# Two graph layers on eight cores: residuals summed in PSUM by TensorE, biases folded into W_O, norms read from PSUM, loads and orders anew

### Which function is being tuned?

```python
# x (32, 256, 128) f32, adj (32, 256, 256) int32 of 0 and 1; H = 8 heads of 16
def _L0_gnn_ref(src, adj_matrix, ...):
    q = (src @ Wq + bq) by heads; k = (src @ Wk + bk) by heads
    attn = softmax(q k^T / sqrt(dh), axis=-1)
    for r in range(4):
        v_r = src @ Wv[r] + bv[r]
        out = out + einsum('bhij,bhjd->bhid', attn * (adj_matrix == r), v_r)
    x = _ln(src + out @ Wo + bo, g1, beta1)
    ff = gelu(x @ W1 + b1) @ W2 + b2
    return _ln(x + ff, g2, beta2)

def _gat(h, adj, W, a, out_features):
    Wh = h @ W
    e = leaky_relu(Wh @ a[:out_features] + (Wh @ a[out_features:])^T, 0.2)
    return softmax(where(adj > 0, e, NEG), axis=1) @ Wh

def _L1_gnn_ref(x, adj, ...):
    h = _gat(_gat(x, adj, W1, a1), adj, W2, a2)
    h = _layernorm(x + h, g_ln1, b_ln1)
    return _layernorm(h + relu(h @ w_ff1 + b_ff1) @ w_ff2 + b_ff2, g_ln2, b_ln2)
```

### What does the change do?

- Residuals: PE transposes the residual's input (x, the turned feed-forward input, the hop input) into the bank of the sum ahead of the products, so the sums hold the residual; the additions on GpSimd and DVE go. Norms read PSUM and not an SBUF copy.
- Value biases are no longer added to the values. Columns of ones in the padded values (32 columns per head in both terms) carry the sums of the probabilities and of the masked ones, and two small products put the biases of values and output into W_O. Biases of the feed-forward outputs go into the turned inputs, and are taken off the hidden biases again.
- Hop scores: ACT makes 0.2 times the front part, and DVE makes the leaky maximum from that and PSUM in one operation.
- Loads: one queue (SyncE), x of batch 0 with W_Q, W_K and the columns as one transfer; x by tokens and most of the broadcast rows are no longer loaded.
- Warm-up: 44 bf16 products instead of 8 fp32 ones.
- Orders and banks are new on every engine: scores of whole rows of heads over all eight banks, all four batches' attention ahead of the first feed-forward; separate buffers per batch for denominators and mixed values; K of batches 1 to 3 is kept by ACT.

```diff
-                sp.dma_start(x_t[:, 0, :], a["x_t"][:, 0:N]).then_inc(x_in[0], 16)
-                sp.dma_start(w_qk[:], a["w_qk"]).then_inc(wqk_in, 16)
-                sp.dma_start(cols[:], a["cols"]).then_inc(cols_in, 16)
-                sp.dma_start(x_t[:, 1:B, :], a["x_t"][:, N:B * N].rearrange("d (b i) -> d b i", i=N)).then_inc(x_in[1], 16)
-                sp.dma_start(wv[:, 0:R, :], a["w_v"].rearrange("p (r d) -> p r d", r=R)).then_inc(wv_in, 16)
+                sp.dma_start(first[:], a["first"]).then_inc(first_in, 16)
+                sp.dma_start(x_rest[:], a["x_rest"]).then_inc(x_in, 16)
+                sp.dma_start(wv[:, 0:2, :], a["w_v"][:, 0:2 * D].rearrange("p (r d) -> p r d", r=2)).then_inc(wv_in, 16)
+                for b in range(B):
+                    sp.dma_start(adj_in[:, b], a["adj_t"][:, b]).then_inc(adj_here[b], 16)
+                sp.dma_start(w_late[:, W_O:W_1], a["w_late"][:, W_O:W_1]).then_inc(late_in[0], 16)
+                sp.dma_start(w_late[:, W_1:W_F1], a["w_late"][:, W_1:W_F1]).then_inc(late_in[1], 16)
+                sp.dma_start(w_late[:, W_F1:W_END], a["w_late"][:, W_F1:W_END]).then_inc(late_in[2], 16)
+                sp.dma_start(rows[:], a["rows"].partition_broadcast(128)).then_inc(rows_in, 16)
+                sp.dma_start(wv[:, 2:R, :], a["w_v"][:, 2 * D:R * D].rearrange("p (r d) -> p r d", r=2)).then_inc(
+                    wv_more_in, 16)
                 sp.dma_start(bvb[:, 0:R, :], a["bv"].partition_broadcast(128)).then_inc(bv_in, 16)
-                sp.dma_start(w_late[:, W_O:W_1], a["w_late"][:, W_O:W_1]).then_inc(late_in[0], 16)
-                sp.dma_start(rows[:], a["rows"].partition_broadcast(128)).then_inc(rows_in, 16)
-                sp.dma_start(x_tok[:], a["x_tok"]).then_inc(xtok_in, 16)
-                sp.dma_start(w_late[:, W_1:W_END], a["w_late"][:, W_1:W_END]).then_inc(late_in[1], 16)
...
+                def spread_value_biases():
+
+                    pool.wait_ge(late_in[0], 16)
+                    nc.gpsimd.tensor_tensor(bv_diff[:], cols[:, COL_BV + 1:COL_BV + 2], cols[:, COL_BV:COL_BV + 1],
+                                            ALU.subtract).then_inc(bias_step, 1)
+                    pool.wait_ge(bias_step, 1)
+                    nc.gpsimd.tensor_scalar(bias_cols[:].rearrange("p n d -> p (n d)"), heads_01, bv_diff[:, 0:1], None,
+                                            ALU.mult).then_inc(bias_step, 1)
+                    pool.wait_ge(bias_step, 2)
+                    nc.gpsimd.tensor_copy(bias_cols[:, 0, DH:DH + 1], cols[:, COL_BV:COL_BV + 1]).then_inc(
+                        bias_cols_ready, 1)
...
-                spread_a(); bias_values(0); code(0); code(1); code(2); code(3); split_max(0); sum_rows(); hide(0)
-                bias_values(1); hide(1); hide(2); hide(3); bias_values(2); bias_values(3); residual(0, 0)
-                residual(1, 0); residual(2, 0); residual(3, 0); split_max(1); split_max(2); invert_std(0, 0)
-                residual(0, 1); split_max(3); invert_std(0, 1); invert_std(1, 0); residual(0, 2); residual(1, 1)
-                invert_std(2, 0); residual(2, 1); invert_std(1, 1); residual(1, 2); invert_std(3, 0); residual(3, 1)
-                invert_std(2, 1); residual(2, 2); invert_std(3, 1); residual(3, 2); invert_std(0, 2); residual(0, 3)
-                invert_std(1, 2); residual(1, 3); invert_std(2, 2); residual(2, 3); invert_std(0, 3)
-                invert_std(3, 2); residual(3, 3); invert_std(1, 3); invert_std(2, 3); invert_std(3, 3)
+                value_weights(); spread_value_biases(); split_max(0); split_max(1); spread_a(); code(0); code(1)
+                code(2); code(3); split_max(2); hide(0); hide(1); hide(2); hide(3); split_max(3); invert_std(0, 0)
+                invert_std(1, 0); invert_std(2, 0); invert_std(3, 0); invert_std(0, 1); invert_std(1, 1)
+                invert_std(2, 1); invert_std(3, 1); invert_std(0, 2); invert_std(1, 2); invert_std(2, 2)
+                invert_std(3, 2); invert_std(0, 3); invert_std(1, 3); invert_std(2, 3); invert_std(3, 3)
...
-                def edges(b, h):
-
-                    act.wait_ge(wh2_kept[h], b + 1)
+                def slant(b, h):
+
                     act.wait_ge(front_mm[h], b + 1)
-                    for c in range(NC):
-                        nc.scalar.activation(edge[b][:, c, :], bank[FRONT_BANK[h][b]][:, 0:N], ACT.Identity,
-                                             bias=wh2[b][:, c:c + 1]).then_inc(edge_ready[h], 1)
+                    nc.scalar.mul(slanted[b], bank[FRONT_BANK[h][b]][:, 0:N], SLOPE).then_inc(slanted_ready[h], 1)
...
-                def keep_busy(times):
+                def keep_busy(to, times):
 
                     for k in range(times):
-                        nc.tensor.matmul(MIX_BANK[:, 0:128], mean_w[:], mean_w[:], start=True, stop=True)
+                        nc.tensor.matmul(bank[to][:, 0:128], ones_b[:], ones_b[:], start=True, stop=True)
...
+                def fold_value_biases():
+
+                    pe.wait_ge(bias_cols_ready, 1)
+                    for n in range(2):
+                        last = nc.tensor.matmul(bank[BIAS_BANK][:, D * n:D * n + D], bias_cols[:, n, :], w_out, start=True,
+                                                stop=True)
+                    last.then_inc(bias_mm, 1)
...
+                def turn_into_sum(to, src):
+                    for c in range(NC):
+                        nc.tensor.matmul(to[:, D * c:D * c + D], src[:, 128 * c:128 * c + 128], ident[:],
+                                         is_transpose=True, start=(c == 0), stop=False, skip_group_check=True)
+
                 def attention_sum(b):
 
+                    to = bank[SUM_BANK[0][b]]
+                    turn_into_sum(to, x_t(b))
                     if b == 0:
-                        pe.wait_ge(late_in[0], 16)
+                        pe.wait_ge(wo_ready, 1)
                     pe.wait_ge(mix_ready, b + 1)
                     for n in range(2):
                         for c in range(NC):
-                            last = nc.tensor.matmul(bank[SUM_BANK[0][b]][:, D * c:D * c + D],
-                                                    mixed[:, n, 128 * c:128 * c + 128], wo[:, n, :],
-                                                    start=(n == 0 and c == 0), stop=(n == 1), skip_group_check=True)
+                            last = nc.tensor.matmul(to[:, D * c:D * c + D], mixed[b][:, n, 128 * c:128 * c + 128],
+                                                    wo[:, n, :], start=False, stop=(n == 1), skip_group_check=True)
                     last.then_inc(sum_mm[0], 1)
...
+                    pe.wait_ge(maxt_ready, 1)
+                    fold_hidden_bias(0)
+                    pe.wait_ge(s_max, 20)
+                    prepare()
+                    pe.wait_ge(s_max, 22)
+                    scores(3, 0)
+                    pe.wait_ge(hid_bias_ready[0], 1)
+                    pe.wait_ge(prep_kept, 1)
+                    scores_t(0, 0)
+                    pe.wait_ge(s_max, 25)
+                    fold_hidden_bias(1)
+                    pe.wait_ge(exp_done, 1)
+                    fold_value_biases()
+                    pe.wait_ge(exp_done, 2)
+                    turn_max(1)
+                    pe.wait_ge(hid_bias_ready[1], 1)
+                    scores_t(0, 1)
+                    pe.wait_ge(maxt_ready, 2)
+                    pe.wait_ge(wo_ready, 1)
+                    scores(3, 1)
+                    pe.wait_ge(exp_done, 5)
+                    more_values(more); values(0, 0, 0, more); values(0, 0, 1, more)
+                    pe.wait_ge(s_max, 30)
+                    turn_max(2)
                     pe.wait_ge(exp_done, 8)
-                    pe.wait_ge(s_max, 18)
-                    scores_both(1, 0, 0, 2, 0, 1)
-                    values(0, 1, 1, more)
-                    pe.wait_ge(exp_done, 10)
-                    pe.wait_ge(s_max, 20)
-                    scores_both(1, 0, 1, 2, 1, 0)
+                    scores_t(1, 0); values(0, 1, 0, more); values(0, 1, 1, more)
...
+                    values(3, 0, 0, more); values(3, 0, 1, more); values(3, 1, 0, more); values(3, 1, 1, more)
+                    turn(0, 0); attention_sum(2); hidden(0, 0, 0)
+                    pe.wait_ge(normed[0], 2)
+                    hidden(0, 0, 1); attention_sum(3)
+                    pe.wait_ge(normed[0], 3)
+                    turn(1, 0); turn(2, 0)
+                    pe.wait_ge(hid_act[0], 1)
+                    ff_sum(0, 0, 0); ff_sum(0, 0, 1)
+                    pe.wait_ge(turned[0], 3)
+                    hidden(1, 0, 0); turn(3, 0); hidden(1, 0, 1)
+                    pe.wait_ge(hid_act[0], 3)
+                    ff_sum(1, 0, 0); turn(0, 1); ff_sum(1, 0, 1); front_wh(0, 0); front(0, 0); hidden(2, 0, 0)
+                    hidden(2, 0, 1)
...
+                keep_busy(7, 44)
```

(140 more changed lines are left out.)

586 lines of the change are left out of this document (249 added, 337 removed).

### Where does the old version spend its time?

How to read it: one execution, slowest core, us unless ns; L and a number is a source line. 1 busy time by engine, 2 the same in 40 slices (tenths; PEclk the granted TensorE clock), 3 DMA queues, 4 the chain that set the end, 5 groups by cost and what they waited for, 6 DMA issues and landing times.

```text
span 153.4 us, 2542 instructions; the slowest of 8 cores (142.8 to 153.4 us)
## 1 busy us (share of the span) xinstructions
PE 120.8 (79%) x898; PEld 83.7 (55%) x898; DVE 101.8 (66%) x292; ACT 77.4 (50%) x169; POOL 62.6 (41%) x88
## 2 busy tenths in 40 slices
PE   6361599999690694998999799999939779787940
PEld 6240455676450243544574286798729559575930
DVE  6010534433896039989938998866997988987681
ACT  3020095224522125247992599976964678544510
POOL 2010072559999200353022941467732510547230
PEclk9965555557999559999999999999995999999995
DMA  3898980000000000000000000000000000001111
GB/s 78 256 181 143 271 346 11 0 0 4 0 0 0 0 4 0 2 2 6 0 4 0 0 0 4 0 0 0 6 0 0 0 2 0 0 4 34 36 38 43
DMA packets 3121, 5.67 MB, mean 37 GB/s; under 512 B 416, under 2 KB 1696, under 8 KB 2976
## 3 DMA queue, kind: packets, MB, share of 16 engines
q1 hardware_dynamic: 2528, 4.40, 10.5%
q10 hardware_dynamic: 576, 1.05, 3.2%
HBM read 4.93 MB, written 0.52 MB: 36 GB/s over the span
## 4 chain that ended last, share of the span: by engine, by line
PE 47%; DVE 17%; POOL 15%; DMA 8%; issue 6%; SPq 2%; ACT 2%; POOLq 1%; DVEq 0%; ACTq 0%
PE bank L541 10%; DMA bvb<-in_bv 8%; PE bank L460 6%; PE bank L466 5%; PE bank L589 5%; PE bank L598 4%; POOL inv_std L277 4%; PE bank L424 4%; DVE hid L970 3%; POOL hidden_bias L210 3%; POOL v_one L222 3%; PE bank L433 3%; DVE norm L927 3%; PE bank L570 2%; POOL resid L262 2%
## 5 line engine op out<-in xcount | busy, mean ns | idle before, releaser
L844 DVE TENSOR_REDUCE neg_max<-bank 128x2 f32<-128x512 f32 x32 | 20.6, 684 | 17.1 <-PE bank L460 17.1
L277 POOL TENSOR_TENSOR inv_std<-var_eps,mhalf 128x2 f32<-128x2 f32 x16 | 12.5, 783 | 35.1 <-DVE var_eps L921 34.9
L344 ACT ACTIVATE probs<-bank 128x512 f32<-128x512 f32 x32 | 17.1, 597 | 17.3 <-PE bank L470 17.3
L460 PE MATMUL bank<-k_f,q_eo 32*128 32x256 f32 x128 | 22.2, 507 | 0.9 <-ACT q_eo L306 0.9
L862 DVE SCALAR_TENSOR_TENSOR probs_one<-codes,probs 128x1024 f32<-128x1024 int8 x16 | 19.9, 1246 | 2.5 <-ACT probs L344 2.4
L466 PE MATMUL bank<-q_eo,k_f 32*128 32x512 f32 x64 | 17.2, 681 | 3.8 <-ACT probs L344 3.2
L598 PE MATMUL bank<-w_late,hid 128*128 128x128 f32 x128 | 17.2, 278 | 0.0
L589 PE MATMUL bank<-ff_in,w_late 128*128 128x256 f32 x64 | 16.1, 386 | 0.7 <-ACT ff_in L357 0.7
L598 PEld LDWEIGHTS bank<-w_late,hid 128*128 128x128 f32 x128 | 15.8, 191 | 1.5 <-ACT hid L366 1.2
L460 PEld LDWEIGHTS bank<-k_f,q_eo 32*128 32x128 f32 x128 | 13.3, 240 | 4.3 <-ACT q_eo L306 1.3
L366 ACT ACTIVATE hid<-bank,cols 128x256 f32<-128x256 f32 x32 | 12.9, 478 | 3.4 <-PE bank L589 3.4
(11 more groups left out here) (91 smaller groups left out, 228.5 us busy)
## 6 DMA issues: line engine op xcount, KB each, us to landing
adj_in<-in_adj_t ACTq DMA_DIRECT2D x4, 256.0 KB, 7.3
w_late<-in_w_late SPq DMA_DIRECT2D x1, 1024.0 KB, 17.0
rows<-in_rows SPq DMA_DIRECT2D x1, 704.0 KB, 15.1
x_tok<-in_x_tok SPq DMA_DIRECT2D x1, 512.0 KB, 15.7
out<-norm SPq DMA_DIRECT2D x4, 128.0 KB, 2.1
w_late<-in_w_late SPq DMA_DIRECT2D x1, 385.0 KB, 13.6
x_t<-in_x_t SPq DMA_DIRECT2D x1, 384.0 KB, 10.8
wv<-in_w_v SPq DMA_DIRECT2D x1, 256.0 KB, 12.5
```

The lines of the kernel that those rows point to most:

```text
L277: nc.gpsimd.tensor_tensor(inv_std[b][:], var_eps[b][:], mhalf[:], ALU.pow).then_inc(inv_done[n], 1)
L344: nc.scalar.activation(probs[:, 4 * c + p, :], bank[p][:, :], ACT.Exp).then_inc(exp_done, 1)
L460: mm = nc.tensor.matmul(bank[p][:, N * odd:N * odd + N], q_eo[b][heads(p), odd, 128 * c:128 * c + 128], k_f[b][heads(p), :], start=True, s ...
L844: nc.vector.tensor_reduce(neg_max[b][:, c, :, p], bank[p][:, :].rearrange("p (j i) -> p j i", j=2), AX, ALU.max, negate=True).then_inc(s_m ...
```

### How fast was the old version?

| | before |
|---|---|
| median of 3 runs | 154.88 us (154.86 to 154.94) |
| span of the profiled execution, slowest core | 153.4 us |
| PE busy | 120.8 us (79%) |
| DVE busy | 101.8 us (66%) |
| ACT busy | 77.4 us (50%) |
| POOL busy | 62.6 us (41%) |
| mean granted TensorE clock, that core | 0.863 |

### What was expected?

Two front waits, on value biases and GpSimd's split, were taken to bound the kernel more than any engine's throughput. Savings of 7, 7, 3 and 4 us, less 8 given back, plus 3 for grouping: 154.9 - 16, about 139 us, range 129 to 148.

### Faster or slower?

Change in run time: -22.2%.

The kernel after takes 120.21 us (median of 4 runs, 119.83 to 120.61), the kernel before, timed beside it, 154.87 us; the ratio is 0.7784, 95% interval 0.7741 to 0.7828. The forecast was faster, at 139 us with a range of 129 to 148. The direction held; the gain was 34.7 us where 16 were forecast.

What follows compares the result with a forecast made beforehand.

Steps and rivals of the forecast that it cites:

- the clock: Front of the kernel: more warm-up and an unbroken start lift part of the work from granted clock 0.50, 3 us off.
- The start: Start of PE's chain: bias load leaves the path, where it cost a 12.40 us wait; 7 us off.
- GpSimd's queue: Between 40 and 60 us: clearing GpSimd ahead of batch 1's maxima split frees most of PE's 7.4 idle us; 7 off.
- Additions gone from DVE: Near-full middle of DVE: 16 residual sums, 6.5 us, and copies of k and one column go; 4 us off.
- the residual's transposes on PE: Second half, carried by PE: 32 more transposes, about 7 us, 4 on the path, the rest filling waits.
- Orders and banks: Whole kernel: attention of all batches first, to about 62 us; 4 us of gaps given back, 3 gained by grouping.
- grouped scores: Attention: eight scores and products grouped over all banks with fewer waits, 3 us off.
- gaps in the second half: After attention: feed-forward and hops overlap only each other, norm chains exposed; 4 us given back.
- The rival: Second half: PE idles, clock falls, norms hold banks longer; 22 us or more back, about 157 us; slower 0.06.
- The long warm-up: Front of the kernel: more warm-up, counted together with an unbroken start as 3 us off through the clock.

Runs made afterwards that it cites:

- three front edits: Kernel before with adjacency loads moved to SyncE's queue, batch 1's maxima split earlier, and 44 bf16 warm-up products for 8 fp32: 145.70 us against 153.80.

### Why the gain was twice the forecast

The main cause of the measured 34.7 us is that PE (TensorE) stopped waiting for other engines and loads, and so kept its clock. Over the slowest core's span PE's idle time fell from 32.7 to 10.4 us, and the busy time lost to the lower clock, 1.2 instead of 2.4 GHz, from 15.5 to 1.7 us; PE's work at full clock stayed, 105.3 and 106.0 us. Which edits took the waits away is shown for about 12 us; for 21.3 us it stays open, as told below. "Median core" is the median span of all eight cores over all executions of a kernel: it fell from 146.6 to 116.7 us.

- The step that failed first was the clock. The forecast took 3 us for it, for an unbroken start. It was 13.8 us on the slowest core, and the median of the eight cores' losses in the profiled execution was 7.9 us, nothing after the change. In the kernel before, PE has four gaps of 2.5 to 4.9 us on the slowest core, at 5.0, 12.2, 46.3 and 111.2 us, and the granted clock is at the lower level from 9.0 to 36.5, from 50.0 to 57.0 and from 115.0 to 118.5 us. The Trainium skill, "TensorE: Matmul & The Clock Gate", section "HAM oscillation — how this bites in real kernels", says that gaps of TensorE between bursts throw it back to the lower clock; the traces agree, with a gap of 6.0 us put into the kernel after as the test: the clock was at 0.50 behind it and the time rose by 7.3 us. Two cores of one run show the price by itself: with three edits to the front of the kernel before, one core took 143.3 us at a mean clock of 0.891, another 131.4 at 0.982, with 1.3 us between their idle times. As the metric is the slowest of eight cores, it takes the worst of these. The kernel after has no gap over 1 us between its first product and its last hop, and its cores' spans lie within 2.7 us.
- The start, 7 us by the forecast, for taking the value biases' load off PE's path. All adjacency loads moved to one queue in the kernel before gave 3.8 us (5.2 on the median core), with the first value product at 12.19 instead of 17.11 us; PE's wait for the biases stayed as long, 4.8 us after 4.9. In the kernel after that wait is gone, and the second group of scores starts at 11.13 instead of 20.82 us, since it no longer stands behind the value product. The Trainium skill, "DMA: Bandwidth & Descriptors", section "Queues, rings and completion order", says that each DMA engine serves its queues in turn; the trace agrees as far as it goes: without the second queue the rest of x landed 5.5 us after its issue instead of 10.8. The size of the step fits: the wait for the biases put back into the kernel after, 6.0 us long there, cost 7.3 us.
- GpSimd's queue, 7 us by the forecast. With only the split of batch 1's maxima moved ahead of residual additions, PE's wait for it fell from 4.9 to 0.9 us and the time by 6.1 us (147.7 us). The runs scatter (143.8 to 153.9); the median core fell by 6.5 us, and in the profiled stretch from 42 to 64 us idle and low clock fell by 5.0 us. The size fits.
- The two steps together are not their sum on the slowest core: loads in one queue, earlier split and long warm-up in the kernel before took 145.7 us, 8.1 less. On the median core they are: 5.2 and 6.5 us alone, 11.5 together. In each execution of that variant the core that ended last had a mean clock of 0.88 to 0.91.
- Additions gone from DVE (4 us by the forecast) and the residual's transposes on PE (7 us, 4 of them on the path). The old residual scheme put into the kernel after costs 4.2 us (124.4); leaving the transposes out saves 1.3 us (119.0). So taking the additions away was worth 5.4 us, 124.4 less 119.0, near the forecast's 4, while the transposes cost 1.3 us and not 4. The forecast priced them by a turn behind a wait, two in 0.44 us; in a filled PE two take 0.22. Without them PE's busy time fell by 2.3 us, and 1.6 us of idle came back (10.4 to 12.0).
- Orders and banks, the other failed step. The forecast counted 3 us for grouped scores and took 4 off for gaps in the second half, a net loss of 1. Attention did end near the 62 us forecast, at 59.05, but feed-forward and hops kept PE 20.00 of 20 us busy from 60 to 80 us, where exposed norm chains were expected; behind 64 us PE's idle time went from 14.4 down to 7.0 us, and 6.1 and 5.7 us of these stand behind PE's last product. Between the kernel before with the three front edits (145.7 us) and the kernel after with the old residual scheme (124.4 us) lie 21.3 us (13.6 on the median core). By the spans, 143.3 and 122.0, these are 6.5 us of idle, 13.3 of low clock and 1.6 of work. They belong to the new orders and banks together with the value biases off GpSimd, K kept by ACT, the joined first load, the loads left out and the one-operation leaky maximum; these were not run apart, and how the 21.3 us divide among them stays open.
- The rival, PE idle in the second half with a fallen clock, at about 157 us, did not come: the granted clock is 1.00 from 32 to 100 us. Its price was also mis-added, as 22 us on top of 139 are 161.
- The long warm-up, which the forecast counted with the clock, did nothing: with 8 fp32 products in place of 44 bf16 ones the kernel took 119.7 us (119.5 to 122.4).

### What carries over to other kernels?

Before pricing a change by rows, split each core's span into PE's idle time, busy time lost to low clock, and work at full clock; the first two, 48.2 of 153.4 us here, are what a change of orders can reach, and the low clock has to be counted with the gap that stands ahead of it. On several cores take the slowest, since the same program lost 1.7 us to the low clock on one core and 13.3 on another; for the worth of an edit look at the median core too, where the front edits added up. Check the record of the granted clock by the length of equal products: 2.08 us for four of them on a core whose record said full clock, 1.13 where it was. A step that adds work to the busiest engine ahead of a wait can cost a fraction of its busy time: 1.3 of 6.4 us for the residual's transposes.

### What did the runs show of the hardware that was not expected?

- The lower clock (0.50 in the record, 1.2 GHz) outlasts the gap by very different times. In the kernel before, core 4 stayed at 0.50 from 9.0 to 36.5 us, with PE busy 8.00 of 8.00 us from 24 to 32; with a gap of 6.0 us put into the kernel after, no core stayed low for more than 7 us at a time. Behind a gap of 1.9 us in the kernel before the clock fell on core 0 (53.0 to 56.5 us) and not on core 4 (gap at 58.7 us). What makes the difference was not found.
- The record of the granted clock can miss a low spell. On core 1 of the kernel before it shows 1.00 from 4 to 40 us, but the first four value products took 2.08 us there, as on core 4 at 0.50 (2.07), where the kernel after takes 1.13 at 1.00, and PE's work at full clock comes out at 117.2 us, on core 4 at 105.3. So all eight cores of the kernel before made these products at the lower speed. Core 1 and core 4 of the kernel before, then the kernel after (start and length in us):

```profile
15.55 2.08 PE L433 MATMUL bank<-wv,x_t 128*128 128x256 f32 x4 [3.06 <-DVE bvb L824]
17.11 2.07 PE L433 MATMUL bank<-wv,x_t 128*128 128x256 f32 x4 [4.92 <-DVE bvb L824]
12.21 1.13 PE L440 MATMUL bank<-wv,first 128*128 128x256 f32 x4
```

- The kernel after has one low spell, on its slowest core alone, from 25.0 to 28.5 us with no gap over 1 us ahead of it; from 22 to 24 us PE was busy 1.32 us, from 24 to 26 us 2.00. It costs 1.7 us. With the short warm-up four cores have it, without the transposes two.
- DVE's statistics on PSUM took 288 ns against 281 on SBUF, and the normalisation 401 against 386 (128x128 fp32 each): reading the sum from its bank costs 7 and 15 ns more.
